# Two waits of GpSimd in the prologue, and another order of sums, moves and layers in the last frame

## What was changed

GpSimd waits in the prologue until the third quarter of batch 0 has landed, before it issues the fourth, and until the second quarter of batch 1 has landed, before it issues the rest. Four sums of the first outer layer of the last batch but one go from VectorE to ScalarE, and two of the second outer layer of the last batch from ScalarE to VectorE. Three moves of the perceptron's first group are on VectorE, and not one, and the last product of the first group comes behind the first layer of the second group, in another bank.

```diff
-TAIL_MOVERS = (("scalar",) * 6 + ("vector",),
+TAIL_MOVERS = (("scalar",) * 4 + ("vector",) * 3,
                ("scalar", "vector", "scalar", "vector", "scalar", "vector", "scalar"))
-VECTOR_SUMS = {(2, 1): 4, (2, 2): 8, (1, 1): 7, (1, 2): 6}
+TAIL_ORDER = tuple((0, i) for i in range(6)) + tuple((1, i) for i in range(4)) + ((0, 6), (1, 4), (1, 5), (1, 6))
+VECTOR_SUMS = {(2, 2): 8, (1, 1): 7, (1, 2): 8}
...
+            def gather_and_wait(b, first, last):
+
+                gather(b, first, last)
+                pool.wait_ge(gathered[b][last // QF - 1], GATHER)
+
...
             pool.wait_ge(ids_first, 16)
-            gather(0, 0, NF)
+            gather_and_wait(0, 0, 3 * QF)
+            gather(0, 3 * QF, NF)
             pool.wait_ge(ids_loaded, 16)
-            gather(1, 0, NF)
+            gather_and_wait(1, 0, 2 * QF)
+            gather(1, 2 * QF, NF)
             gather(2, 0, QF)
...
             multiply(LAST, 4)
-            vector_sum(LAST - 1, 1, 12, 16)
             outer_pieces(LAST - 1, 2)
             vector_sum(LAST - 1, 2, 8, 16)
             outer_pieces(LAST, 1)
             vector_sum(LAST, 1, 9, 16)
             outer_pieces(LAST, 2)
-            vector_sum(LAST, 2, 10, 16)
-            tail_vector_move(0, 6)
+            vector_sum(LAST, 2, 8, 16)
+            tail_vector_move(0, 4)
+            tail_vector_move(0, 5)
             tail_vector_move(1, 1)
             tail_vector_move(1, 3)
+            tail_vector_move(0, 6)
             tail_vector_move(1, 5)
...
             sum_outer(LAST - 1, 1, 8, 12)
+            sum_outer(LAST - 1, 1, 12, 16)
             mlp_in(LAST, "mlp_b")
             rectify(LAST, 2)
             rectify(LAST, 3)
-            sum_outer(LAST - 1, 1, 12, 16)
...
             sum_outer(LAST, 2, 6, 8)
-            sum_outer(LAST, 2, 8, 10)
-            tail_move(0, 4)
-            tail_move(0, 5)
             move_feat(LAST)
...
             form_feat(LAST)
-            tail_y(0)
             tail_h1(1, 0)
             tail_h1(1, 1)
             tail_h1(1, 2)
             tail_h1(1, 3)
+            tail_y(0)
             tail_h2(1, 0)
```

More of the change, by code:

```diff
@@ L255, in tail_moves @@
         def tail_moves(g, i, engine):
-            return sum(TAIL_MOVERS[at // MLP_STEPS][at % MLP_STEPS] == engine for at in range(MLP_STEPS * g + i))
+            return sum(TAIL_MOVERS[at][step] == engine for at, step in TAIL_ORDER[:TAIL_ORDER.index((g, i))])
         def wait_tail_moved(waiter, g, i):
@@ L262, in wait_tail_moved @@
             moved = {"scalar": tail_moved, "vector": vector_moved}[engine]
-            waiter.wait_ge(moved, tail_moves(g, i + 1, engine))
+            waiter.wait_ge(moved, tail_moves(g, i, engine) + 1)
         def tail_bank(g, i):
@@ L270, in tail_bank @@
                 at = 0 if g == 0 else MC - n
-                return t_ps[0:1, 2, :, :].rearrange("p f s -> p (f s)")[:, at:at + n]
+                return t_ps[0:1, 2 if g == 0 else 0, :, :].rearrange("p f s -> p (f s)")[:, at:at + n]
             if g == 0 and i < 3:
@@ L472, in tail_vector_move @@
                 src = tail_bank(g, i)
-                dve.wait_ge(tail_ready, MLP_STEPS * g + i + 1)
+                dve.wait_ge(tail_ready, TAIL_ORDER.index((g, i)) + 1)
                 if i == M1 + M2:
@@ L632, in tail_move @@
                 src = tail_bank(g, i)
-                act.wait_ge(tail_ready, MLP_STEPS * g + i + 1)
+                act.wait_ge(tail_ready, TAIL_ORDER.index((g, i)) + 1)
                 if i < M1:
```

## What the kernel has to compute

```python
e = stack([tbl_f[ids[:, f]] for f in range(16)], axis=1)      # 2048 x 16 x 256
xk, outs = e, []
for i in range(3):
    z = einsum('bfe,bge->bfge', e, xk).reshape(B, 256, 256)   # products of all pairs f, g
    z = swapaxes(z, 1, 2)
    z = relu(einsum('bcl,oc->bol', z, Ws[i]) + bs[i][None, :, None])
    z = sum(z, axis=-1)                                       # 2048 x 16
    outs.append(z)
    xk = broadcast_to(z[:, :, None], (B, 16, 256))
h = concatenate([concatenate(outs, axis=1), dense_ctx], axis=1)   # 2048 x 64
h = maximum(h @ W_top1 + b_top1, 0)                           # 512
h = maximum(h @ W_top2 + b_top2, 0)                           # 256
y = h @ W_top3                                                # 1
```

## Where the time went without the edit

| | before |
|---|---|
| median of 3 runs | 607.42 us (604.97 to 609.47) |
| profiled execution, its own time | 605.98 us |
| span of its profile | 603.8 us |
| VectorE (DVE) busy | 551.7 us, 91% |
| ScalarE (ACT) busy | 495.9 us, 82% |
| TensorE (PE) busy | 479.9 us, 79% |
| GpSimd (POOL) busy | 469.5 us, 78% |

### Its profile

One profiled execution on the slowest core, in us unless ns is written; L12 is line 12 of the kernel. 1 busy time (PEld: TensorE's weight loads), 2 busy tenths in 40 slices (PEclk: granted clock), 3 DMA queues, 4 the chain that ended last, 5 costly groups with the idle time before them and its releaser, 6 DMA issues.

```text
span 603.8 us, 10749 instructions
## 1 busy us (share of the span) xinstructions
PE 479.9 (79%) x4014; PEld 194.6 (32%) x4014; DVE 551.7 (91%) x326; ACT 495.9 (82%) x1427; POOL 469.5 (78%) x354
## 2 busy tenths in 40 slices
PE   5134887778786888889989879888979779878987
PEld 5011332323232333323233323333333323423344
DVE  1146999999999999999999999999999999999995
ACT  1002459798989989999989899999989898999876
POOL 6771088887888888888888888888888888886911
PEclk9565989989899989999999998989999988999999
DMA  3530021122122221222122221222122212220000
GB/s 99 151 113 29 1 69 56 53 71 58 58 62 71 62 58 58 70 71 56 59 63 71 64 59 55 70 71 62 55 61 71 67 57 59 65 71 1 2 1 0
DMA packets 14332, 35.41 MB, mean 59 GB/s; under 512 B 5493, under 2 KB 5879, under 8 KB 14266
## 3 DMA queue, kind: packets, MB, share of 16 engines
q0 software_dynamic: 12288, 33.57, 19.4%
q1 hardware_dynamic: 1994, 1.17, 0.7%
HBM read 34.71 MB, written 0.01 MB: 58 GB/s over the span
## 4 chain that ended last, share of the span: by engine, by line
DVE 30%; ACT 24%; issue 13%; POOL 13%; PE 12%; another core or an unknown queue 7%; DMA 1%; ACTq 0%; DVEq 0%
DVE prod L398 25%; ACT outer L599 13%; POOL x_rows L323 8%; PE z_ps L790 6%; POOL intra L337 5%; DVE outer L446 3%; ACT outer L589 3%; ACT xt L536 3%; ACT relu L555 2%; ACT sq L544 2%; PE t_ps L753 2%; PE zs_ps L805 1%; PE turn_ps L854 1%; DVE outer L464 1%
## 5 line engine op out<-in xcount | busy, mean ns | idle before, releaser
L398 DVE TENSOR_TENSOR prod<-t_ps,xt 128x2048 f32<-128x2048 f32 x190 | 420.9, 2282 | 30.1 <-remote 10.9
L323 POOL DMA_INDIRECT x_rows<-in_tbl,ids_sb x256 | 246.1, 961 | 71.8 <-issue 68.9
L599 ACT ACTIVATE outer<-outer,bias_sb 128x256 f32<-128x256 f32 x487 | 241.7, 514 | 5.9 <-DVE outer L446 5.9
L337 POOL TENSOR_TENSOR intra<-xt 128x1024 f32<-128x1024 f32 (+4 forms) x90 | 210.1, 2352 | 36.0 <-PE z_ps L790 29.9
L790 PE MATMUL z_ps<-prod,w_sb 128*32 128x512 f32 x1520 | 192.0, 617 | 42.5 <-DVE prod L398 37.5
L536 ACT ACTIVATE xt<-t_ps 128x512 f32<-128x512 f32 x128 | 75.2, 604 | 65.1 <-remote 47.9
L446 DVE TENSOR_TENSOR outer<-y_ps,z_all 128x1536 f32<-128x1536 f32 (+2 forms) x66 | 110.6, 1718 | 4.7 <-ACT outer L589 2.3
L753 PE MATMUL t_ps<-ident,x_rows 128*128 128x128 f32 x512 | 83.4, 293 | 26.2 <-issue 11.4
L599 ACT ACTIVATION_READ_ACCUMULATOR outer<-outer,bias_sb 128x1 f32 x487 | 100.7, 207 | 0.0
L790 PEld LDWEIGHTS z_ps<-prod,w_sb 128*32 128x32 f32 x1520 | 46.7, 111 | 131.0 <-issue 99.2
L753 PEld LDWEIGHTS t_ps<-ident,x_rows 128*128 128x128 f32 x512 | 57.6, 146 | 90.0 <-issue 68.6
(11 more groups left out here) (61 smaller groups left out, 199.7 us busy)
## 6 DMA issues: line engine op xcount, KB each, us to landing
x_rows<-in_tbl,ids_sb POOLq DMA_INDIRECT x256
w_sb<-in_w SPq DMA_DIRECT2D x1, 512.0 KB
feat<-in_dense SPq DMA_DIRECT2D x1, 128.0 KB
w_sb<-in_w SPq DMA_DIRECT2D x1, 128.0 KB
ids_sb<-in_ids SPq DMA_DIRECT2D x1, 120.0 KB
ident<-in_identity SPq DMA_DIRECT2D x1, 64.0 KB, 2.1
w_sb<-in_w0t SPq DMA_DIRECT2D x1, 64.0 KB
sel_sb<-in_sel SPq DMA_DIRECT2D x1, 48.0 KB
```

What stands on the lines that cost most here:

```text
L323: pool.indirect_dma_start(out=x_rows[:, par, f, :], out_offset=None, in_=tables[f], in_offset=bass.IndirectOffsetOnAxis(ap=ids_sb[:, NF * ...
L337: pool.tensor_tensor(intra[:, pair, :, q:, at:at + n], x[:, :, q:, 0:n], x[:, :, q:, d * P:d * P + n], ALU.mult).then_inc(intra_done, 1)
L398: dve.tensor_tensor(prod[:, m % PROD_RING, half, :].rearrange("p (f g s) -> p f g s", f=QF, g=QF), t_ps[:, tbank(b, q, half), :, :].unsque ...
L599: act.activation(outer[:, o // OP, o % OP, :], outer[:, o // OP, o % OP, :], ACT.Relu, bias=bias12_sb[:, layer - 1, o:o + 1], accum_out=z_ ...
```

## A guess before measuring

The prediction took VectorE's steady work from about 60 us, plus losses in the prologue and last frames, as the time: 607.4 - 6 (prologue) - 2 + 0.7 (last frames), about 600 us, range 592 to 609.

## On the chip

Run time went down by 2.0%.

| | before | after |
|---|---|---|
| median | 609.53 us (604.97 to 611.76, 10 runs) | 596.92 us (594.12 to 600.98, 10 runs) |
| ratio | 1 | 0.9804, 95% interval 0.9772 to 0.9836 |
| profiled execution, its own time | 605.98 us | 594.4 us |
| span of its profile | 603.8 us | 592.6 us |
| VectorE busy | 551.7 us, 91% | 549.4 us, 93% |

A forecast was written before the change was run, and what follows sets the result against it.

The forecast's parts named there:

- The reading of the stall: Prologue: TensorE turned rows early, but ScalarE copied them ten and twenty microseconds later because signals come late while gathers are issued.
- The pause: Prologue: waiting for rows after 12 gathers and after 8 of batch 1 costs about 2 us each.
- The term for the prologue: Prologue: the copy at 50.00 starts near 39, up to 11 us gained, about half taken back; 6 us counted.
- as foretold in kind: Prologue: the fourth quarter may hold VectorE until the later end of gathers, near 53, taking back about half the gain.
- The term for the last frames: Last frames: 2 us gained by moving sums to ScalarE, about 0.7 us given back by VectorE's sums and the output product.
- sooner outer products of the last batch but one: Last frames: ScalarE doing the sums frees the outer products near 573, before 575.14; 2 us gained.
- The sum of 3.00 us: Last frames: one VectorE sum took 3.00 us ahead of the outer products; ScalarE does those sums at 0.7 us or less.
- The strongest way to the other side: Prologue: stall ends only with the last issue, pushed back 4 to 5 us by the waits; time about 610 us.
- the 607.4 that the sum starts from: Whole kernel: starting time in us from which the forecast subtracts its gains to reach about 600 us.

## Looking back

### Why the prediction was right, and which sizes were wrong

The main cause of the 2.0% is that GpSimd stops issuing gathers in the prologue for about 2 us; the first of the two stops shows the whole gain by itself. With the two waits alone the kernel took 592.22 us, ratio 0.9716 (0.9658 to 0.9775); with the first wait and the new last frames, without the second wait, 596.3 us, 0.9786 (0.9726 to 0.9846); with both waits on rows that had already landed, so that GpSimd does not pause, 608.86 us, 0.9986 (0.9950 to 1.0022); with about 2 us of other GpSimd work in place of each wait, 597.93 us, 0.9794 (0.9727 to 0.9861).

The reading of the stall was right. The prediction took it that the rows were there early and that signals came through late while gathers were issued, so that a pause would let them through. After the change TensorE turns (transposes) the second quarter at 14.95 us, as before (14.81), and ScalarE copies it at 19.96 and not at 29.61. The late signals are TensorE's. In the trace of the kernel before, the semaphore by which TensorE tells of a finished turn is updated at 23.93, 29.59, 39.41 and 49.91 us, and the product and copies that waited for it started at 23.96, 29.61, 39.44 and 50.00; the turn that the copy of 39.44 waited for had ended at 20.85. Signals of ScalarE were not late beside them: that copy took 0.60 us, and VectorE's product behind it began at 40.07. What holds TensorE's signals up was not tried, nor whether it is the issuing of gathers or the transfers that it starts.

The Trainium skill, page "SBUF — State Buffer", section "SBUF: two separate sides", has the rule that inside the engines only the port pair of VectorE and GpSimd contends and ScalarE waits for nobody. That rule is one of ports and does not cover this stall: ScalarE's copy was late by more than VectorE's product (29.61 against 23.96 us in the kernel before).

The pause was sized rightly at about 2 us each: GpSimd stood for 2.04 and 2.06 us. That agrees with the about 2 us that the Trainium skill gives as the fixed part of such a transfer (page "DMA: Bandwidth & Descriptors", section "Anatomy of one DMA — SWDGE (gpsimd) path").

The term for the prologue was too small: 11 us at most, about half of it given back, so 6. By the start of VectorE's 7th product 22.3 us were won, since the first pause alone brings the copy that had started at 50.00 us forward to 24.17; the prediction had put it near 39. Some 8 us were given back, as foretold in kind, but not on the fourth quarter of batch 0, whose late copy at 37.57 us did not hold VectorE. They went under the last twelve gathers: there TensorE's own matmuls halted, 16 of them from 48.01 to 55.16 us, the turn behind them began at 56.81, and VectorE stood 7.81 us until 59.59. A tile of batch 1 that was copied late, at 54.14 us, was not the reason: with the waits alone it was copied at 47.36, and VectorE still stood 6.53 us until 58.23. With 14.4 us left at the 13th product and some 2.7 lost on the way, the term measured 11.7 us by the last batch. Where the 2.7 us went is open; over the same stretch the profiles of the other kernels came out between 2.3 us lost and 1.5 us gained against the kernel before, so it may be no more than the spread of profiles.

The term for the last frames had the wrong sign: 2 us gained and 0.7 given back, so 1.3 gained. With that part of the change alone the kernel took 606.05 us against 603.76, ratio 1.0030 (1.0002 to 1.0058); from the first outer products of the last batch but one to the end it took 41.2 us, before 40.7. The step that failed is that sooner outer products of the last batch but one move the end. They do start 2.2 us sooner, but in the changed kernel ScalarE then waits 1.65 us for TensorE, whose row of work (the last contractions, matmuls for the outer layers, and 14 transposes of a constant that nothing reads, 1.75 us) starts those transposes 15.0 us after the first outer products, before 14.9. So only 0.4 us arrives at the last batch. Behind it 0.7 us are lost because VectorE has eight sums in the last layer where it had six (13.7 us from its first products to the turn of the sums, which now waits for VectorE and waited for ScalarE before, when it took 13.0), and 0.2 more behind that turn, where the first group's output product of 1.45 us now stands ahead of the last group's second layer. The sum of 3.00 us that the prediction took for a cost of VectorE's sums was a single one; the three behind it took 0.47 us each. It ended just behind a GpSimd product that ran from 564.44 to 573.53 us, and whether that product held it was not tried.

The strongest way to the other side, that the stall ends only with the last issue and the pauses only delay that (610 us), is ruled out by the copies at 19.96 and 24.17 us. That 596.9 us was measured against 600 forecast is in part luck. The gain was 12.6 us by the medians and 7.3 in the forecast; the two errors have opposite signs, 5.7 us too little for the prologue and 1.8 too much for the last frames; and the kernel before took 609.5 us in the ten runs, not the 607.4 that the sum starts from.

The second wait could not be shown to bring anything: with the first alone the kernel took 596.3 us, 0.9786 (0.9726 to 0.9846), although the tile copied at 37.57 us then comes at 43.22.

### What to carry to other kernels

When an engine stands for many microseconds for something that the trace shows done, look at what runs unbroken during the wait; here rows of gathers issued back to back on GpSimd cost 10 us and more while the data had long landed. A break in that row, by a wait or by other work of the same engine, is worth trying before any data movement is changed, and a wait that is already passed is the control that tells the pause from the instruction. Parts of a change are worth measuring apart: here the waits alone took 592.22 us and the whole change 596.92. Relief on one engine moves the end only as far as the next engine's own row of work lets it: in the last frames 2.2 us became 0.4.

### What the runs showed of the hardware that was not expected

With gathers of GpSimd every 1.25 us (0.95 us of issue and 0.30 between), signals of TensorE were on time in the first gathers of the prologue (a copy at 10.04 us, the trace's update of the semaphore at 10.01) and then late. ScalarE's copies in the kernel before started 13.7 us (29.61) to 18.6 us (39.44) behind the end of their turns, in the changed kernel 3.5 us (42.72) to 7.8 us (54.14) where they were late. With a short product behind every second gather, 2.9 us for two in place of 2.5, they were on time (0.7 us from the start of a turn to the product that waited for it), and the kernel took 590.9 us against 603.76, ratio 0.9782 (0.9739 to 0.9826). Whether it is the mean pace or the breaks of 0.7 us was not told apart.

Late in such a row TensorE itself runs haltingly: in the changed kernel 16 matmuls that wait for a signal only before the first took from 48.01 to 55.16 us, where 16 of the same line took 1.90 us in the last frames; the granted clock was 1.00, the level of 2.4 GHz, in both stretches. With the waits alone, too, matmuls of the first layer halted under the last gathers, 16 of them from 50.40 to 55.51 us, where 16 of the same line took 1.92 us from 34.96. What makes them halt no run here shows.
